# x transposed into another PSUM bank, and exponentials, gelus and table loads in another order

## The diff under test

x is transposed into bank 7 instead of bank 2, after the weighted sum instead of ahead of it, and ScalarE copies it after v instead of before. Bank 7 also holds the transposes of the probabilities and of the output, so TensorE waits for the copy of x ahead of the next unit's transposes of the output. The hidden layer's three blocks go to banks 1, 5 and 6 instead of 0, 1 and 5. On ScalarE the exponentials of the third unit (k = 2) run at the end of k = 1, ahead of the load of the gelu table; the load back moves from behind the gelus to behind the copy of v in k = 2; in k = 2 the squares and the copy of q and k come ahead of the copy of the output; the split of the next weights moves from k = 1 to k = 2.

```diff
-        FABG = (bank[0], bank[1], bank[5])
+        FABG = (bank[1], bank[5], bank[6])
...
# ScalarE
+                    if k == 2:
+                        if not live_ff(p, 2) and live(p, k, 2):
+                            exps3(Unit(p, k - 2))
+                        if live(p, k, 0):
+                            squares(at, 0, QKB[at.half], u_qka_ps, u_sqa)
+                        if live(p, k, 1):
+                            take_T(Unit(p, k - 1), 0, u_ta_ps, u_qkTa)
+                        if live(p, k, 3):
+                            take_oT(Unit(p, k - 3))
...
                     if live(p, k, 0):
+                        take_v3(at)
                         if at.half == 1:
-                            take_xT3(at.bpair, TB_[:, 0:P], nx(at, 2))
-                        take_v3(at)
+                            take_xT3(at.bpair, PT3[:, 0:P], nx(at, 2))
+                        if k == 2 and live_ff(p, 2):
+                            act.preload_act_table_set("natural_log_exp_and_others")
                         inverse_norm(at)
-                    if k == 1 and live(p, k, 0):
+                    if k == 2 and live(p, k, 0):
                         split_wq(...)
...
                     if k == 1 and live_ff(p, 2):
+                        if live(p, k, 1):
+                            exps3(Unit(p, k - 1))
                         act.preload_act_table(ACT.Gelu)
                         for j in range(FB):
                             gelu(Ff(p, 2), j)
-                        act.preload_act_table_set("natural_log_exp_and_others")
...
# TensorE
+                    if at.half == 0 and live(p, k, 1):
+                        pe.wait_ge(x3_hi, nx(Unit(p, k - 1), 2))
                     if live(p, k, 3):
                         transpose_o(Unit(p, k - 3))
...
-                        if ffn and k == 2:
-                            pe.wait_ge(f_h, ff.n * FB + (1 - FB))
                         project_qka(at)
...
-                        if at.half == 0:
-                            pe.wait_ge(x3_hi, nx(Unit(p, k - 1), 2))
                         transpose_qk(Unit(p, k - 1), 0, u_sca, u_ta_ps)
...
                         if ffn and k == 2:
-                            pe.wait_ge(f_h, ff.n * FB + (2 - FB))
+                            pe.wait_ge(f_h, ff.n * FB + (1 - FB))
                         project_qkb(at)
...
                         project_v(at)
-                    if live(p, k, 0) and at.half == 1:
-                        pe.wait_ge(ld_xin[at.bpair], p * 32 + 64)
-                        pe.wait_ge(u_qkTb, nu(Unit(p, k - 1)))
-                        transpose_x3(at.bpair, TB_[:, 0:P])
                     if live(p, k, 2):
                         if ffn and k == 2:
                             pe.wait_ge(f_h, ff.n * FB)
                         weighted_v3(Unit(p, k - 2))
+                    if live(p, k, 0) and at.half == 1:
+                        pe.wait_ge(ld_xin[at.bpair], p * 32 + 64)
+                        transpose_x3(at.bpair, PT3[:, 0:P])
...
                     if live(p, k, 3):
-                        if live(p, k, 0) and at.half == 1:
-                            pe.wait_ge(x3_hi, nx(at, 2))
...
                         hidden(ff, 0)
-                        hidden(ff, 1)
                         if live(p, k, 2):
                             pe.wait_ge(u_o, nu(Unit(p, k - 2)))
+                        hidden(ff, 1)
                         hidden(ff, 2)
```

More of the change, by code:

```diff
@@ L1330, in body @@
                     at = Unit(p, k)
[L1331 to L1338, removed]
+                    if k == 2:
[7 more added lines that the diff above has]
+                            take_oT(Unit(p, k - 3))
+                    else:
+                        if live(p, k, 3):
+                            take_oT(Unit(p, k - 3))
+                        if live(p, k, 0):
+                            squares(at, 0, QKB[at.half], u_qka_ps, u_sqa)
+                        if live(p, k, 2):
+                            exps3(Unit(p, k - 2))
+                        if live(p, k, 1):
+                            take_T(Unit(p, k - 1), 0, u_ta_ps, u_qkTa)
                     if live(p, k, 0):
```

## The computation

```python
for i in range(DEPTH):                                   # DEPTH = 6
    x = attn_layer(shift_tokens(x), Wqkv[i], q_scale[i], k_scale[i], Wo[i]) + x
    x = ffn_layer(shift_tokens(x), ln_g[i], ln_b[i], W1[i], b1[i], W2[i], b2[i]) + x

def attn_layer(x, Wqkv, qs, ksc, Wo):
    q, k, v = ...                      # x @ Wqkv, 16 heads of 64
    q = l2norm(q) * qs; k = l2norm(k) * ksc
    q = q * cos * scale + rotate_half(q) * sin * scale
    k = k * cos * inv + rotate_half(k) * sin * inv
    out = local_attention(q, k, v)     # softmax over the own and the previous window
    return out.transpose(0, 2, 1, 3).reshape(b, n, INNER) @ Wo

def ffn_layer(x, g, bln, W1, b1, W2, b2):
    xn = (x - mu) / jnp.sqrt(var + 1e-05) * g + bln
    a, gate = jnp.split(xn @ W1 + b1, 2, -1)
    return a * jax.nn.gelu(gate, approximate=False) @ W2 + b2
```

## Baseline

| | before |
|---|---|
| time, median of 3 runs (lowest to highest) | 2149.95 us (2148.85 to 2152.9) |
| the profiled execution's own time, and its span | 2153.27 us, 2151.2 us |
| TensorE matmul busy | 1909.4 us (89%) |
| VectorE, ScalarE, GpSimd busy | 1542.9 (72%), 1457.9 (68%), 1165.4 us (54%) |
| chain that ended last | TensorE 57%, issue 18%, ScalarE 14%, VectorE 4% |
| TensorE idle before transposes of probabilities (L1636), for exponentials (L1313), 400 to 2100 us | 55.3 us in 53 waits |
| TensorE idle before transposes of x (L1607), for copies of q and k (L1272), same stretch | 18.1 us in 95 waits |

### One profiled run, no edit

How to read it: one execution, slowest core, us unless ns; L and a number is a source line. 1 busy time by engine, 2 the same in 40 slices (tenths; PEclk the granted TensorE clock), 3 DMA queues, 4 the chain that set the end, 5 groups by cost and what they waited for, 6 DMA issues and landing times.

```text
span 2151.2 us, 94803 instructions
## 1 busy us (share of the span) xinstructions
PE 1909.4 (89%) x35512; PEld 1552.1 (72%) x35512; DVE 1542.9 (72%) x3057; ACT 1457.9 (68%) x3387; POOL 1165.4 (54%) x1208
## 2 busy tenths in 40 slices
PE   5699999178999999999999999999999999999993
PEld 3488888156777777777777777777777777777772
DVE  4544444756878878787777877787877878787874
ACT  1255555256777777777777787777778777777772
POOL 1011111455666666666666666666666666666661
PEclk7699999689999999999999999999999999999996
DMA  3000000122222222222222222222223222222221
GB/s 123 3 6 4 4 4 3 31 62 70 68 64 74 64 77 65 70 69 65 76 65 73 64 68 74 70 70 64 72 64 79 64 68 70 68 66 64 72 65 29
DMA packets 178533, 125.43 MB, mean 58 GB/s; under 512 B 67413, under 2 KB 177214, under 8 KB 178238
## 3 DMA queue, kind: packets, MB, share of 16 engines
q1 hardware_dynamic: 178494, 124.93, 22.6%
HBM read 24.66 MB, written 1.05 MB: 12 GB/s over the span
## 4 chain that ended last, share of the span: by engine, by line
PE 57%; issue 18%; ACT 14%; DVE 4%; POOL 1%; ACTq 0%; DMA 0%; DVEq 0%; POOLq 0%; SPq 0%
PE psum L1666 8%; PE psum L1649 6%; PE psum L1625 5%; ACT qkT L1272 5%; PE psum L1578 5%; PE psum L1580 4%; PE psum L1579 4%; PE psum L1697 4%; ACT pr L1313 3%; PE psum L1657 3%; PE psum L1529 2%; PE psum L1536 2%; PE psum L1603 2%; PE psum L1636 2%; ACT sq L1267 2%
## 5 line engine op out<-in xcount | busy, mean ns | idle before, releaser
L708 POOL TENSOR_TENSOR ra<-rt 128x512 f32<-128x512 f32 x384 | 492.4, 1282 | 508.6 <-DVE rt L988 506.8
L988 DVE TENSOR_TENSOR rt<-psum,rot_tab 128x1024 f32<-128x1024 f32 x384 | 468.5, 1220 | 220.2 <-ACT sq L1267 220.2
L716 POOL TENSOR_TENSOR qks<-ra,rn 128x512 f32<-128x512 f32 x384 | 392.5, 1043 | 71.4 <-ACT rn L1308 71.4
L1578 PE MATMUL psum<-wh,xTh 128*128 (+1 forms) x576 | 280.3, 487 | 1.4 <-DVE rt L988 0.8
L996 DVE TENSOR_REDUCE ssq<-sq 128x8 f32<-128x512 f32 x384 | 259.7, 676 | 0.0
L1267 ACT ACTIVATE sq<-psum 128x512 f32<-128x512 f32 x384 | 230.1, 599 | 24.6 <-PE psum L1580 19.2
L1603 PE MATMUL psum<-ident,qks 128*128 128x128 f32 x1536 | 240.2, 279 | 1.1 <-POOL qks L716 1.1
L1272 ACT ACTIVATE qkT<-psum 128x512 f32<-128x512 f32 x384 | 233.2, 607 | 2.6 <-PE psum L1603 2.6
L1278 ACT ACTIVATE oT<-psum 128x512 f32<-128x512 f32 x192 | 114.6, 597 | 176.9 <-PE psum L1657 176.4
L1580 PE MATMUL psum<-wh,xTl 128*128 (+1 forms) x576 | 230.0, 399 | 0.0
L1666 PE MATMUL psum<-wo,oT 128*128 (+1 forms) x1536 | 218.3, 285 | 12.6 <-issue 3.8
(11 more groups left out here) (158 smaller groups left out, 4145.9 us busy)
## 6 DMA issues: line engine op xcount, KB each, us to landing
vw<-v SPq DMA_DIRECT2D x1152, 65.0 KB, 2.0
vw<-v SPq DMA_DIRECT2D x384, 32.5 KB, 1.8
wst<-in_w_qkv_chunks SPq DMA_DIRECT2D x57, 192.0 KB, 2.4
xin<-x SPq DMA_DIRECT2D x100, 32.0 KB
xin<-x SPq DMA_DIRECT2D x100, 31.8 KB
wo<-in_w_o_chunks SPq DMA_DIRECT2D x48, 64.0 KB, 2.4
lnz<-x SPq DMA_DIRECT2D x96, 31.8 KB
wkv<-in_L_xattn_Wkv SPq DMA_DIRECT2D x1, 2048.0 KB, 10.8
```

The source lines that it names most:

```text
L708: pool.tensor_tensor(halves(ra[:, ab, :]), halves(rt[:, ab, 0, :]), halves(rt[:, ab, 1, :])[:, :, ::-1, :], ALU.add).then_inc(add_done, 1)
L716: pool.tensor_tensor(qks[:, ab, :].rearrange("p (g d) -> p g d", d=DH), ra[:, ab, :].rearrange("p (g d) -> p g d", d=DH), rn[:, ab, :].uns ...
L988: dve.tensor_tensor(rt[:, ab, :, :].rearrange("p c (a h d) -> p c a h d", h=HQ, d=DH), qk_bank.rearrange("p (a h d) -> p a h d", h=HQ, d=D ...
L1578: pe.matmul(ps, xh, whi, start=True, stop=False)
```

## Measured

Change in run time: -1.6%.

| | before | changed |
|---|---|---|
| time, median | 2151.43 us (2148.85 to 2154.37, 4 runs) | 2115.77 us (2114.24 to 2119.27, 4 runs) |
| ratio | | 0.9836, 95% interval 0.9817 to 0.9855 |
| profiled execution's own time, span | 2153.27 us, 2151.2 us | 2114.24 us, 2112.2 us |
| TensorE matmul busy | 1909.4 us (89%) | 1902.9 us (90%) |
| VectorE, ScalarE busy | 1542.9, 1457.9 us | 1535.5, 1471.7 us |

The kernel became 1.6% faster. No engine has notably less to do; TensorE waits less. The chain that ended last, of the page after: issue fell from 18% to 12% and ScalarE from 14% to 9%, while VectorE rose from 4% to 12%.

The account below looks back on a forecast made before the run. TensorE and ScalarE were taken to set the pace in turn. 0.4 + 0.35 = 0.75 us a pass, over some 46 full passes 34 us, gave 2117 us, 8 times in 10 between 2100 and 2140.

Parts of the forecast that it names:

- The order: Third unit, subtraction's end to TensorE's transposes of the probabilities: 5.11 us becomes about 4.9, gaining 0.2 us a pass.
- The late load back: ScalarE's later table load delays the norms' inverse by about 0.4 us, which the next transposes of q and k can spare.
- The transpose of x: Second and fourth units: moved behind the weighted sum, it costs the same 0.30 us but loses a wait of about 0.34.
- the second unit's gain: Second unit's earlier weighted sum: about 0.2 us a pass is kept, since VectorE's subtraction follows it by that much.
- The fourth unit's 0.35 us: Fourth unit, x's transpose without its wait: 0.35 us a pass, added in full to the 0.4 from the other terms.
- The way to a slower kernel: ScalarE's chain from subtraction to o's copy takes 6 us, not 4.9: 0.35 us a pass slower, 2166 us; slower 0.07.

## Looking back

### Why the prediction was right in its sum and wrong in its shares

The main cause: ScalarE's new order, together with the feed-forward's other banks, took 0.45 us off each pass of 34.26 us. With these alone, x transposed as before, the kernel took 2132.32 us against 2153.77 us (ratio 0.9903, 95% interval 0.9881 to 0.9925), and the whole change has 0.9836. The move of x gave the rest: alone, 2142.74 us (ratio 0.9949, 0.9932 to 0.9966), and on top of the order 0.30 us a pass. The passes add up: 0.45 for the order, 0.18 for x in the second unit, 0.08 for x in the fourth, 0.04 more when both are moved, 0.75 in all, which is what was forecast (0.75 a pass, 34 us in all, 2117 us; measured 2115.77).

- The order: about 4.9 us from the subtraction to the third unit's transposes of the probabilities, 0.2 us gained. Right in mechanism, too small in size. One table load leaves this path and another takes its place, as forecast, and the stretch fell from 5.09 to 4.77 us. The mis-sized term is the gelus: they were taken at 1.37 us, the squares 0.1 earlier, from rows in which the third hidden block was still being computed and the third gelu started 0.52 us after the second; now that the exponentials and the load come first, they start 0.36 to 0.37 us apart, run in 1.20 us, and the squares start 1.08 us after the first. Another 0.09 us came behind the transposes, up to the output projection (4.82 to 4.73), which was not forecast and whose cause stays open.
- The late load back delays the norms' inverse by about 0.4 us, and there is time to spare. Right: the inverse starts 8.55 us after the subtraction's end instead of 8.15. Put back to its early place, right behind the gelus, it made the kernel 85 us slower than the changed one, at 2200.91 us; in its late place the transposes of q and k, which need the norms' inverse, waited 0.9 us in all for it, as good as nothing (1.1 us before).
- The feed-forward's other banks got no term of their own in the forecast and yet carry the order. With the whole change but the blocks in banks 0, 1 and 5 the kernel took 2171.93 us, slower than before, since the third unit's first projection then waits 0.93 us a pass for the gating.
- The transpose of x costs the same 0.30 us in its new place but waits for nothing, so 0.34 us goes in each of two units. Too large. The weighted sum does start 0.49 us earlier (0.32 us behind the last projection matmul instead of 0.81), but the transpose behind it puts the next product 1.06 us after the weighted sum's start instead of 0.66, 0.40 more, where ahead of it it had cost 0.23. So the product starts only 0.09 us earlier. Up to each unit's output projection TensorE was 0.16 to 0.20 us earlier; the rest came between the product and that projection, ahead of which the wait for the copy of x no longer stands.
- About 0.2 us of the second unit's gain is kept, since VectorE's subtraction follows the earlier weighted sum. Right: 0.18 us a pass with only that unit moved (2121.78 us against 2155.09 us, ratio 0.984). VectorE had waited 0.20 us for the weighted sum ahead of its reciprocal in both moved units (19.3 us in 96 waits before, 5.6 us in 7 in the changed kernel), and its subtraction came 0.19 us earlier.
- The fourth unit's 0.35 us comes on top. Wrong, and this is the step that failed. With only that unit moved the kernel took 2130.67 us against 2155.09 us, and the pass fell by 0.08 us against the order alone. Up to the fourth unit's output projection TensorE was 0.19 us earlier, but 0.11 of it was gone by the next pass's first projection matmul: from the transposes of o to it took 0.60 us instead of 0.49, with the wait for the copy of x now ahead of them. ScalarE's squares and VectorE's list follow that matmul and so came only 0.08 us earlier. TensorE gained 0.21 us more on the first unit's product of q and k, which was worth nothing: at the next transposes of o it stood idle for 0.27 us, waiting for VectorE, which had the layer norm's output and then o to finish. The forecast took the next pass's first unit to shift as a whole, and gave the moved wait no cost.
- The way to a slower kernel, 6 us for ScalarE's chain instead of 4.9, did not come: 4.77 us. With the load put back early the chain took 6.21 us, and the kernel 2200.91.

So two errors of opposite sign, 0.25 us too little for the order and 0.27 us too much for the fourth unit, left the sum right; that it met the measured time so closely is luck.

Some things stay open. With the fourth unit's x moved, the first unit's product of q and k takes 0.84 us on TensorE where it took 1.01 before, and the profile names no wait for the difference; it is part of the 0.21 us above. That the wait for the copy of x costs the 0.11 us by standing ahead of the transposes of o is read from the traces and was not run by itself. Nor were the split of the next weights, moved from the second to the third unit with the rest of ScalarE's order, and the new banks under the old order.

### What to carry to other kernels

Where two engines take turns, follow the list of the engine that releases the wait, from the last input it cannot move (here VectorE's subtraction) to the release, and take from between them whatever the waiting engine does not need; a table load that must happen belongs where only slack is behind it. A gain is worth what the next meeting of engines leaves of it, so carry each term on to the next wait for an engine that was not made faster, and ask what a wait costs in the place it is moved to. And when a stage's end does not move between two traces, that can be a gain and a loss of one size: undo the parts one at a time before calling it nothing.

### What the runs showed of the hardware

- A table load overlaps nothing on ScalarE. Activations that follow each other started 0.48 us apart though each lasts 0.60 us; the load of 1.28 us started 0.02 us after an activation's end and the next began 0.01 to 0.02 us after it. Put between gelus and squares it cost 1.42 us. The Trainium skill, page "ScalarE: Activation LUTs", section "What ACT_TABLE_LOAD costs", has 1283 ns for the load, and this trace agrees; the drain of 1380 ns that the page adds to each switch shows nowhere in these rows.
- Idles of TensorE of 2.04 us, once a pass, were followed by a granted clock of 0.50 in some passes and not in others: a pass with it took 36 us, one without it 35 us. In the changed kernel, with 0.63 us in that place, three neighbouring passes were granted 1.00.
